# One of eight experts in an expert-choice layer computed for all tokens, in turn with the gathered quarters of the other seven

**Profiler page.** One profiled execution on the slowest core, in us unless ns is written; L12 is line 12 of the kernel. 1 busy time (PEld: TensorE's weight loads), 2 busy tenths in 40 slices (PEclk: granted clock), 3 DMA queues, 4 the chain that ended last, 5 costly groups with the idle time before them and its releaser, 6 DMA issues. The chain is left out here.

```text
span 3917.6 us, 60844 instructions
## 1 busy us (share of the span) xinstructions
PE 3408.2 (87%) x21095; PEld 2093.4 (53%) x21148; DVE 2881.1 (74%) x6442; ACT 1905.4 (49%) x3463; POOL 1587.4 (41%) x1031
## 2 busy tenths in 40 slices
PE   5999999887999997577757888888886999999987
PEld 3666666555777763344433433343333666666653
DVE  7888888555777767433328999999997777777765
ACT  2555556324665652122227777777773333333325
POOL 2311111452221210488848888888883011111112
PEclk9999999998999998789878999999998999999999
DMA  6333332004444424233333333232331222222211
GB/s 152 93 89 88 88 89 66 1 1 108 99 99 106 98 64 139 52 43 43 44 67 98 92 107 99 94 91 77 103 93 56 90 86 87 88 87 87 88 58 44
DMA packets 244836, 318.41 MB, mean 81 GB/s; under 512 B 46706, under 2 KB 158036, under 8 KB 233893
## 3 DMA queue, kind: packets, MB, share of 16 engines
q1 hardware_dynamic: 210612, 293.22, 27.2%
q0 software_dynamic: 22528, 17.32, 3.4%
q10 hardware_dynamic: 11392, 3.97, 0.5%
HBM read 256.13 MB, written 57.08 MB: 80 GB/s over the span
## 5 line engine op out<-in xcount | busy, mean ns | idle before, releaser
L574 DVE TENSOR_REDUCE a_Mx<-a_Sx 128x2 f32<-128x512 f32 (+1 forms) x1024 | 590.3, 618 | 173.7 <-PE a_Sx L626 128.0
L2215 POOL TENSOR_TENSOR a_inp<-a_dtu,a_Bs 128x1024 f32<-128x1024 f32 x256 | 598.7, 2363 | 28.2 <-DVE a_h L2493 18.1
L2493 DVE TENSOR_TENSOR_SCAN a_h<-a_dA,a_inp 128x1024 f32<-128x1024 f32 x256 | 581.3, 2282 | 33.3 <-ACT a_dA L2376 29.1
L2621 PE MATMUL a_Y<-a_hc,g_ident 128*128 128x512 f32 x1024 | 491.3, 608 | 1.4 <-DVE a_hc L2505 0.6
L347 POOL TENSOR_TENSOR a_rest<-a_qk,a_parts 128x512 f32<-128x512 f32 x64 | 75.3, 1177 | 916.9 <-ACT a_parts L399 916.9
L2376 ACT ACTIVATE a_dA<-a_dtA,a_A 128x512 f32<-128x512 f32 x512 | 331.0, 682 | 138.4 <-DVE a_h L2493 137.5
L413 ACT ACTIVATE a_Pr<-a_SA 128x512 f32<-128x512 f32 x512 | 305.1, 596 | 167.8 <-DVE a_SA L524 79.6
L623 PE MATMUL a_Sx<-att_Kp,att_Qp 96*128 96x256 bf16 (+1 forms) x2048 | 346.1, 261 | 42.1 <-DMA att_Qp<-a_crows 18.2
L1962 ACT ACTIVATE f_sg<-f_GB 128x512 f32<-128x512 f32 x272 | 162.7, 598 | 436.2 <-PE f_GB L2038 436.1
L2088 PEld LDWEIGHTS f_OUT<-g_routed_wd,f_hm 128*128 128x128 f32 x2176 | 280.6, 191 | 123.8 <-issue 90.5
L2621 PEld LDWEIGHTS a_Y<-a_hc,g_ident 128*128 128x128 f32 x1024 | 198.0, 195 | 218.5 <-issue 215.8
(11 more groups left out here) (482 smaller groups left out, 6984.9 us busy)
## 6 DMA issues: line engine op xcount, KB each, us to landing
a_Bs<-a_brows SPq DMA_DIRECT2D x256, 256.0 KB, 3.3
f_Cs<-f_crows SPq DMA_DIRECT2D x512, 128.0 KB, 2.9
att_Qp<-a_packing SPq DMA_DIRECT2D x192, 192.0 KB
att_Kp<-a_packing SPq DMA_DIRECT2D x192, 192.0 KB
a_packing<-a_parts SPq DMA_DIRECT2D x64, 384.0 KB
a_Cs<-a_brows SPq DMA_DIRECT2D x48, 256.0 KB, 4.9
a_packing<-a_parts SPq DMA_DIRECT2D x64, 128.0 KB
g_x<-x SPq DMA_DIRECT2D x8, 512.0 KB, 7.3
```

Source lines behind the costliest of these rows:

```text
L574: nc.vector.tensor_reduce(Mx[(k + 2 - (j < LATE)) % 2][:, t, 2 * jj:2 * jj + 2], Sx[t][:, 0:2 * wd].rearrange("p (h q) -> p h q", h=2), AX ...
L2215: nc.gpsimd.tensor_tensor(inp[n % Q][:], dtu[k][:], Bs[n % Q][:].unsqueeze(1).to_broadcast([P, CH, GT]), ALU.mult).then_inc(s["mulB"], 1)
L2493: nc.vector.tensor_tensor_scan(h[n % 2][:].rearrange("p c q -> p (c q)"), dA[m % 2][:].rearrange("p c q -> p (c q)"), inp[n % Q][:].rearra ...
L2621: nc.tensor.matmul(Y[c][:], ident[:], hc[i % Q][:, c], start=(i == 0), stop=(i == N - 1))\
```

**Timings so far.**

| what | value |
|---|---|
| median of three runs | 3902.66 us |
| profiled execution, its span | 3917.6 us |
| PE busy in the whole span | 3408.2 us (87%) |
| DVE busy | 2881.1 us (74%) |
| POOL busy | 1587.4 us (41%) |
| first gather to the start of the last scatter (L1273, L1284) | 1595.4 to 2017.0 us |
| scatters, L1284 x128 | 202.3 us busy on POOL |
| gathers, L1273 x128 | 125.2 us busy on POOL |
| scan product of the next part, L2505, 128x1024, two inputs | 1221 ns each |

**Computes.**

```python
E, N = 8, 8192                                   # experts, tokens
k = ceil(N * 2.0 / E)                            # 2048 tokens per expert
scores = softmax(xt @ Wr, axis=-1)
G, idx = top_k(scores.T, k)                      # each expert chooses its tokens
X_in = xt[idx]
h = gelu(einsum('ekd,edh->ekh', X_in, W1) + b1[:, None, :])    # width 512
X_e = einsum('ekh,ehd->ekd', h, W2) + b2[:, None, :]
contrib = (G[..., None] * X_e).reshape(E * k, D)
out = zeros((N, D)).at[idx.reshape(-1)].add(contrib)
```

**Change tried.** The last of the eight experts is no longer gathered and scattered. It is computed for all 8192 tokens, in sixteen dense groups of 512 rows that are normalised from x in SBUF; a share per token (its score where the expert chose it, else zero, turned back from the selection mask) scales the result, which is written over x. The 28 quarters of the other seven experts remain gathered. The order is four dense groups, then twelve times two quarters and one dense group, then four quarters, 44 items in all. The sum is loaded back into a new buffer, `carry`, and added to x on VectorE ahead of the statistics; the state-space part places two of its sets of buffers in `carry`.

```diff
     QUARTERS = K // GT
-    GROUPS_E = E * QUARTERS
+    DENSE = E - 1
+    GROUPS_E = DENSE * QUARTERS
+    FIRST = 4
+    items = [("dense", g) for g in range(FIRST)]
+    for g in range(FIRST, GROUPS):
+        n = 2 * (g - FIRST)
+        items += [("chosen", n), ("chosen", n + 1), ("dense", g)]
+    items += [("chosen", n) for n in range(2 * (GROUPS - FIRST), GROUPS_E)]
+    at_item = {item: i for i, item in enumerate(items)}
...
+            EARLY = {-1: (0,), 0: (1, 2), 1: (3, 4)}
+
+            def expert_of(i):
+
+                kind, n = items[i]
+                return DENSE if kind == "dense" else n // QUARTERS
+
+            def lists_at(i):
+
+                if i in EARLY:
+                    return EARLY[i]
+                if i < 0 or items[i][0] == "dense" or items[i][1] + LEAD >= GROUPS_E:
+                    return ()
+                return (items[i][1] + LEAD,)
+
+            def scaled_by(n):
+
+                return G * (at_item["chosen", n] + 1)
...
                 for lo, hi, back in res["back"]:
-                    sp.dma_start(x[:, lo:hi], sum_v[:, lo:hi]).then_inc(back, 16)
+                    sp.dma_start(res["carry"][:, lo:hi], sum_v[:, lo:hi]).then_inc(back, 16)
...
                     g.wait_ge(listed, n + 1)
-                    wait(g, scaled, G * (n - NX + 1))
+                    if n >= NX:
+                        g.wait_ge(scaled, scaled_by(n - NX))
...
+                def norm_rows(i):
+
+                    if i >= len(items) or items[i][0] != "dense":
+                        return
+                    g = items[i][1]
+                    if g >= 2:
+                        v.wait_ge(xn_used, at_item["dense", g - 2] + 1)
+                    normed(nc, v, res, xn[g % 2], g, res["rstd"], xn_ready)
+
+                def finish(i):
+
+                    kind, n = items[i]
+                    v.wait_ge(down_mm, i + 1)
+                    if kind == "dense":
+                        v.wait_ge(xn_ready, G * (n + 1))
+                        for t in range(G):
+                            nc.vector.tensor_scalar(x[:, G * n + t], OUT[i % 2][:, t], share[:, G * n + t:G * n + t + 1],
+                                                    None, ALU.mult).then_inc(scaled, 1)
+                        return
+                    e = n // QUARTERS
+                    if n >= NY:
+                        v.wait_ge(added[n % NY], 64 * (n // NY))
+                    for t in range(G):
+                        nc.vector.tensor_scalar(Y[n % NY][:, t], OUT[i % 2][:, t], xg[n % NX][:, t, D + e:D + e + 1],
+                                                None, ALU.mult).then_inc(scaled, 1)
+
+                v.wait_ge(copied, 16)
+                norm_rows(0)
+                norm_rows(1)
...
+                for i in range(-1, len(items)):
+                    norm_rows(i + 3)
+                    for n in lists_at(i):
+                        if n + 1 < GROUPS_E:
+                            mark(n + 1)
+                        place(n)
+                    if i >= 0:
+                        finish(i)
...
+                def turn(i):
+                    kind, n = items[i]
+                    if kind == "dense":
+                        pe.wait_ge(xn_ready, G * (n + 1))
+                    else:
+                        pe.wait_ge(gathered[n % NX], 64 * (n // NX + 1))
+                    wait(pe, xt_ready, i)
                     for t in range(G):
-                        last = nc.tensor.transpose(T[:, t * P:t * P + P], xg[n % NX][:, t, 0:D], ident[:])
+                        rows = xn[n % 2][:, t] if kind == "dense" else xg[n % NX][:, t, 0:D]
+                        last = nc.tensor.transpose(T[:, t * P:t * P + P], rows, ident[:])
                     last.then_inc(xn_used, 1)
...
+                for i in range(-2, len(items)):
+                    now = lists_at(i) if i >= -1 else ()
+                    if i + 2 < len(items):
+                        turn(i + 2)
+                    if len(now) == 2:
+                        lists(now[0])
+                    if 0 <= i + 1 < len(items):
+                        up(i + 1)
+                    for n in now[-1:]:
+                        lists(n)
+                    if i == 0:
+                        pe.wait_ge(bias_ready, 3 * 16)
+                    if i >= 0:
+                        down(i)
...
+            pe.wait_ge(chosen, 1)
+            for j in range(BL):
+                last = nc.tensor.transpose(TT[:, j], pre[:, j], res["ident"][:])
+            last.then_inc(turned_back, 1)
...
+            v.wait_ge(turned_back, 1)
+            nc.vector.tensor_tensor(share[:].rearrange("p (j t) -> p j t", j=BL),
+                                    wts[:, :, dense].rearrange("p (j t) -> p j t", j=BL),
+                                    TT[:].rearrange("p j (t e) -> p j t e", e=E)[:, :, :, dense], ALU.mult)
...
-        inp = [sc.sb(f"inp{i}", [P, CH, GT]) for i in range(Q)]
+        halves = [res["carry"][:, i * 8:i * 8 + 8].rearrange("p t d -> p (t d)").rearrange("p (c q) -> p c q", c=CH)
+                  for i in range(2 * Q)]
+        inp, hc = halves[0:Q], halves[Q:2 * Q]
...
                 v.wait_ge(back, 16)
+                then(nc.vector.tensor_tensor(x[:, lo:hi], x[:, lo:hi], res["carry"][:, lo:hi], ALU.add))
...
+    res["carry"] = res["scope"].sb("carry", [P, TILES, D])
```

More of the change, by code:

```diff
@@ L1204, in expert_choice @@
         wts = so.sb("wts", [P, TILES, E])
+        share = so.sb("share", [P, TILES])
         w1, w2 = so.sb("w1", [P, E, C * P]), so.sb("w2", [P, E, C, P])
@@ L1223, in expert_choice @@
         router_scores(nc, res, so, name, w, wts, E, loads, late_loads, rows_v)
-        choose(nc, res, name, wts, E, K, crow, span, rows_v, (same, prior, tcol, small))
+        choose(nc, res, name, wts, E, K, crow, span, rows_v, (same, prior, tcol, small), share, DENSE)
         with ExitStack() as ctx:
@@ L1227, in expert_choice @@
             NX, NY = 6, 3
+            xn = [sc.sb(f"xn{i}", [P, G, D]) for i in range(2)]
             xg = [sc.sb(f"xg{i}", [P, G, ROW]) for i in range(NX)]
@@ L1247, in expert_choice @@
                                     "bsplit bias_ready").split())
+            xn_ready = sc.sem("xn_ready")
             gathered = [sc.sem(f"gathered{i}") for i in range(NX)]
@@ L1278, in scatter @@
                     e = n // QUARTERS
-                    g.wait_ge(scaled, G * (n + 1))
+                    g.wait_ge(scaled, scaled_by(n))
                     if e and n % QUARTERS == 0:
@@ L1343, in place @@
                     nc.vector.tensor_scalar(idx[:, n], skip[:], float(N - 1), 0.0, ALU.min, ALU.max).then_inc(listed, 1)
-                mark(0)
[L1346 to L1358, removed]
+                def norm_rows(i):
[5 more added lines that the diff above has]
+                    normed(nc, v, res, xn[g % 2], g, res["rstd"], xn_ready)
@@ L1360, in _ @@
+                v.wait_ge(copied, 16)
+                norm_rows(0)
+                norm_rows(1)
+                mark(0)
+                for i in range(-1, len(items)):
[6 more added lines that the diff above has]
+                        finish(i)
             @block.scalar
             def _(act):
[L1362 to L1365, removed]
@@ L1367, in gelus, with evac @@
-                def gelus(n):
-                    e = n // QUARTERS
-                    wait(act, down_mm, n - 1)
+                def evac(i):
+                    act.wait_ge(xn_used, i + 1)
+                    wait(act, up_mm, C * (i - 1))
+                    nc.scalar.activation(xnT[i % 2][:], T[:], ACT.Copy).then_inc(xt_ready, 1)
+                def gelus(i):
+                    e = expert_of(i)
+                    wait(act, down_mm, i - 1)
                     for c in range(C):
-                        act.wait_ge(up_mm, n * C + c + 1)
-                        nc.scalar.activation(hT[n % 2][:, c], U[c % 2][:], ACT.Gelu,
+                        act.wait_ge(up_mm, i * C + c + 1)
+                        nc.scalar.activation(hT[i % 2][:, c], U[c % 2][:], ACT.Gelu,
@@ L1373, in gelus @@
                                              bias=b1[:, e, c:c + 1]).then_inc(gelu, 1)
[L1375 to L1379, removed]
+                for i in range(-2, len(items)):
+                    if i + 2 < len(items):
+                        evac(i + 2)
+                    if 0 <= i + 1 < len(items):
+                        gelus(i + 1)
@@ L1392, in lists, with up, down @@
                     last.then_inc(list_mm, 1)
-                def turn(n):
-                    pe.wait_ge(gathered[n % NX], 64 * (n // NX + 1))
-                    wait(pe, xt_ready, n)
+                def turn(i):
[5 more added lines that the diff above has]
+                    wait(pe, xt_ready, i)
                     for t in range(G):
-                        last = nc.tensor.transpose(T[:, t * P:t * P + P], xg[n % NX][:, t, 0:D], ident[:])
```

(42 more changed lines are left out.)

**Outcome.** Run time went down by 0.52%.

The kernel after takes 3884.01 us (median of four runs, 3880.64 to 3884.90) against 3902.51 us before: a ratio of 0.9948, 95% interval 0.9934 to 0.9962. It is 18.5 us faster; 25 us slower was forecast.

What follows compares the result with a forecast made beforehand. TensorE was taken to bound the expert stage: earlier start, 43 items at 9.35 us and closer last scatters gave plus 15 us; adds of 9.8 us made it +25 us, so 3927 us, range 3905 to 3948.

Steps and rivals of the forecast that it cites:

- The bound moves from GpSimd to TensorE: Expert stage: GpSimd's floor falls to about 350 us, TensorE gets 44 items in place of 32 and becomes the bound.
- An item of TensorE at 9.35 us: Expert stage: average TensorE item with small ScalarE stalls; 43 items from first scaling end at about 2024, against 2003.3 before.
- All three kinds of term: TensorE item: two products at 3.85 and 3.84 us; bias product, transposes and lists; small stalls on ScalarE.
- the other three terms: Start about 13.5 us earlier, last scatters 9 us behind an item instead of 15, adds of 9.8 us.
- the lower case: TensorE at full clock without stalls, 8.75 us an item, adds hidden, about 3892 us; faster by over 0.2% had chance 0.09.
- The start, about 13.5 us earlier: Expert stage's start: dense groups need no gather, so first transposes begin 13.5 us earlier, first scaling about 1622, not 1635.7.
- The end of the scatters, 6 us closer to the last item: Expert stage's end: last scatters follow a finished item by about 9 us instead of 15, with no GpSimd backlog left.
- the 9: Expert stage's end: the estimated distance in us from a finished item to the last scatters, 15 before.
- The adds, 9.8 us on the path: Ahead of the statistics: VectorE adds 64 tiles of the carried sum, 9.8 us, on the path since ScalarE already waits.

Runs made afterwards that it cites:

- the later profile of before: The kernel before, unchanged, profiled once more with no edit against the kernel before: 3901.37 us (one run).

**Why the prediction was wrong.**

**The main cause.** The change is faster because TensorE's 44 items in turns take less time than GpSimd's 32 quarters did, and because they start earlier. Before, GpSimd needs about 12.6 us for the four gathers and four scatters of a quarter and is full, while TensorE is busy 78% of the time at a granted clock of about 0.90. After, sixteen dense groups fill those waits: TensorE is busy 100.00 of 100 us at a clock of 1.00 and takes 8.32 us an item, 357.6 us from the first scaling to the last, against 367.0 us before. The first dense groups need no lists and no gathers, which brings the first scaling forward from 37.1 to 24.5 us after the stage's start. The last scatter follows the last scaling 5.5 us sooner. Against that stand the adds ahead of the statistics: from the last scatter to the next part it is 8.3 us longer. That the work has to go in turns was shown by running all dense groups ahead of the quarters: same work, 3982.34 us, 98 us more than with turns. That the early start is the larger part of the net gain was shown by working out the first five lists ahead of the dense groups again: 3895.67 us, with a first scaling at 37.3 us and a nearly unchanged 356.7 us behind it; 11.7 us of the gain were gone and 7.7 left.

**The bound moves from GpSimd to TensorE.** Right: the middle of the stage shows a full TensorE and no wait for a gather. GpSimd is no longer behind but has hardly any room: two quarters cost it 25.3 us, and two quarters and a dense group cost TensorE two items of about 8.5 us and one of about 8.2, also about 25.3. So near a balance was not forecast, and no other ratio of quarters to dense groups was run.

**An item of TensorE at 9.35 us: the step that failed.** The forecast put a dense item without stalls at 8.8 us and a gathered one at 9.2, by the durations of rows, and its average of 9.35 allows some 0.3 us more for stalls on ScalarE. All three kinds of term came out smaller. Neighbouring rows overlap by 0.06 to 0.17 us each, so what counts is start to start: 3.78 and 3.67 us for the two products, 7.45 in place of 7.69. Transposes and bias product, put at 1.1 us together, cost 0.44 and 0.32, so 0.76; the one row of transposes shown ahead of the forecast takes 1.11 us, but it stands at the start of the stage, where the granted clock was 0.50, and at 1.00 the row takes 0.60. And the stalls on ScalarE did not come: from 1604 to 1966 us TensorE's matmuls wait for nothing. Measured: 8.54 us with lists, about 8.2 without, 8.32 on average. Over 43 items that is 44 us less than forecast, and 3927 less 44 is 3883 us, about a microsecond from what was measured. That it fits so closely is in part luck: the other three terms missed by 0.9, 0.5 and -1.5 us, which nearly cancel. Even the lower case that the forecast named and held unlikely, 8.75 us an item and 3892 us in all, had the item too long, and it had the adds hidden, which they were not.

**The start, about 13.5 us earlier, since the first transposes wait for a gather and dense groups need none.** Near in size, at 12.6 us; the reason was wrong in the main. In the profile that the forecast was read from, the first transposes (1605.05) follow the fifth list (1604.53, 0.60 us long) without a wait for a gather; in the other profile of before a wait of 1.35 us for a gather stands between them. With the five lists put ahead of the dense groups, which need no gather, the first transposes came 20.9 us after the stage's first VectorE instruction, as late as in the two profiles of before (18.9 and 20.3 us), against 5.1 us in the kernel after. So it was the lists that held the start, and the change gains by placing dense groups ahead of them. From the first transposes to the first scaling it is 19.4 us after, 16.8 us in the later profile of before and 30.6 us in the one that the forecast was read from; as only differences were reckoned, that slow execution did no harm.

**The end of the scatters, 6 us closer to the last item.** Right in size: 9.5 us in place of 15.0, though the profile that the forecast was read from has 13.7 us (2003.3 to 2017.0) and no row stood for the 9. That no backlog of GpSimd is left is shown: it waits 4.49, 1.06 and 0.63 us for the scaling of three of the last quarters, where in the later profile of before no scatter but the first waits longer for a scaling than the 0.3 us between calls.

**The adds, 9.8 us on the path.** Right in the mechanism, and nearly in size: five adds take 9.31 us of VectorE, and ScalarE's wait for the statistics grows from 9.80 to 18.57 us. Without the adds that wait is 9.80 us again and the stretch 9.3 us shorter, though the time fell by only 5 to 6 us, so that the size stays open between the two.

**Why GpSimd held the gathers and scatters at all.** All 256 indirect transfers of before stand on GpSimd's queue, gathers at 0.95 us and adding scatters at 1.56 us. The Trainium skill, "DMA: Bandwidth & Descriptors", section "SWDGE vs HWDGE vs iDMA", says that an accumulate within a transfer can be issued from GpSimd only; the trace agrees in so far as the scatters that add are all there. The change takes sixteen gathers and sixteen scatters from that queue, and its dense groups put none on it.

**What to carry to other kernels.**

When a stage is bound by one engine and another stands idle a fifth of the time, moving work to the idle one can pay even if it is more work in all, provided that the two kinds take turns: in sequence the same work cost 98 us more. Cost a stream of TensorE work from start to start in rows at the clock that the new stream will have, not from the durations of rows, and not from rows at the start of a stage, where the clock here stood at 0.50. Look in the new order for work that needs none of the stage's set-up; placed first it hides that set-up (here the five lists), which was worth 11.7 us.

**What the runs showed of the hardware.**

The start of a stage can differ between executions of the same kernel: the first scaling of before came 49.5 us after the stage's first VectorE instruction in one and 37.1 us in another. In the faster one TensorE's granted clock averaged 0.97 over ten microseconds that began 6 us after the first transposes, and it stayed at 1.00 (2.4 GHz) in the ten behind. In the slower one it reached 1.00 too, from 1614 to 1620, but TensorE was busy only 2.66 us of these six, with gaps on VectorE and ScalarE as well, and then the clock fell to half (1.2 GHz; 0.51 over the next twelve microseconds). The Trainium skill, "TensorE: Matmul & The Clock Gate", section "Part 1: The HAM clock gate (the "warmup" mystery)", says that the low level is the default, that activity releases it, and that the time of the release differs between runs; the traces agree on the levels, at 0.50 where TensorE waited for lists and 1.00 where it was fed without a break, but the slow start went with a fall behind the gaps and not with a late release alone. What caused the gaps of that one execution was not tried.

The clock differs in the steady part too: in the kernel with all dense groups first, TensorE ran at 1.00 while dense groups followed each other and at 0.91 while quarters made it wait, and its busy time per item was 8.3 us in the one and about 9.8 us in the other (156.26 of 200 us, at 12.6 us a quarter). Of these 1.5 us the lists are 0.33. The rest was not split, but rows of that run point to the clock: behind a wait of 4.25 us for a gather the first product took 6.07 us, with the clock at 0.57 over the seven microseconds, and behind a wait of 1.06 us it took 3.84 us at 1.00.
